# Two passes over the context: keys beside self-attention, then values above LayerNorm 1

**Trace summary.** The page is one execution under the profiler, slowest core; times in us unless marked ns, Lnnn a source line. Parts: engine busy times, 40 slices in busy tenths (PEclk is TensorE's granted clock), DMA queues, the critical chain, the costliest instruction groups (busy, mean ns, idle before and its releaser), DMA issues. The chain is left out here.

```text
span 832.3 us, 12545 instructions
## 1 busy us (share of the span) xinstructions
PE 780.0 (94%) x4006; PEld 656.0 (79%) x4006; DVE 520.8 (63%) x1126; ACT 417.0 (50%) x1579; POOL 367.4 (44%) x331
## 2 busy tenths in 40 slices
PE   5999988699999999999999999999999789589997
PEld 4788866588888888888888888888888668378885
DVE  5665676456566565565565655655567758994636
ACT  5435326465655656556566565565656433112231
POOL 3332344926446355355356346347143469900101
PEclk9999999799999999999999999999999999799999
DMA  9721000201011011011011010010010212200101
GB/s 294 247 55 59 13 25 1 76 26 52 1 52 51 1 52 52 1 52 50 2 50 38 15 52 26 27 51 14 13 52 1 89 64 89 89 0 1 51 1 50
DMA packets 22412, 40.27 MB, mean 48 GB/s; under 512 B 2768, under 2 KB 3152, under 8 KB 22352
## 3 DMA queue, kind: packets, MB, share of 16 engines
q1 hardware_dynamic: 22352, 39.54, 14.8%
HBM read 37.43 MB, written 2.10 MB: 47 GB/s over the span
## 5 line engine op out<-in xcount | busy, mean ns | idle before, releaser
L675 ACT ACTIVATE sx<-sx,neg_max 128x128 f32<-128x128 f32 x256 | 99.8, 391 | 170.1 <-DVE neg_max L912 170.1
L437 POOL TENSOR_TENSOR q_rstd<-q_ms,neghalf 128x4 f32<-128x4 f32 x64 | 64.6, 1010 | 209.7 <-DVE q_ms L894 209.7
L1284 PE MATMUL bank<-wo_hi,at_hi 128*128 128x512 f32 x256 | 106.2, 415 | 4.2 <-DVE at_lo L768 4.2
L1286 PE MATMUL bank<-wo_hi,at_lo 128*128 128x512 f32 x256 | 101.0, 395 | 0.0
L1285 PE MATMUL bank<-wo_lo,at_hi 128*128 128x512 f32 x256 | 100.4, 392 | 0.0
L916 DVE RECIPROCAL rsum<-esum 128x4 f32<-128x4 f32 x64 | 11.4, 179 | 107.7 <-ACT sx L675 107.7
L928 DVE TENSOR_TENSOR x<-x,bank 128x512 f32<-128x512 f32 x64 | 44.0, 687 | 51.9 <-PE bank L1286 51.9
L1248 PEld LDWEIGHTS bank<-k_t,q_t 128*128 128x128 f32 x512 | 68.6, 195 | 8.8 <-issue 2.5
L907 DVE SCALAR_TENSOR_TENSOR sx<-bank,q_rstd,mask_sb 128x128 f32<-128x128 f32 x256 | 71.6, 343 | 5.6 <-POOL q_rstd L437 3.4
L1223 PE MATMUL bank<-wq_hi_a,x_hi 128*128 128x512 f32 x176 | 72.5, 412 | 0.0
L1248 PE MATMUL bank<-k_t,q_t 128*128 128x128 f32 x512 | 69.1, 279 | 3.2 <-issue 2.3
(11 more groups left out here) (175 smaller groups left out, 2088.5 us busy)
## 6 DMA issues: line engine op xcount, KB each, us to landing
raw<-wq_t SPq DMA_DIRECT2D x32, 256.0 KB, 2.8
raw<-wo_t SPq DMA_DIRECT2D x32, 256.0 KB, 2.8
raw<-w SPq DMA_DIRECT2D x24, 256.0 KB, 2.6
kv_raw<-wkv_t SPq DMA_DIRECT2D x16, 256.0 KB, 5.8
cols<-x_cols SPq DMA_DIRECT2D x8, 256.0 KB, 2.7
ctx_raw<-ctx_t SPq DMA_DIRECT2D x8, 256.0 KB, 2.9
rows<-x_rows SPq DMA_DIRECT2D x8, 256.0 KB, 3.1
x<-x_nat SPq DMA_DIRECT2D x1, 2048.0 KB, 11.8
```

The source lines that it names most:

```text
L437: return pool.tensor_tensor(dst, src, neghalf[:, 0:n], ALU.pow)
L675: ins = act.activation(sx[:, h, :], sx[:, h, :], ACT.Exp, bias=neg_max[:, h:h + 1], accum_out=esum[:, h:h + 1])
L1284: pe.matmul(pb[4][:], at_hi[:, h, :], hi, start=(h == 0), stop=False)
L1286: ins = pe.matmul(pb[4][:], at_lo[:, h, :], hi, start=False, stop=(h == R - 1))
```

**Old kernel.**

| | before |
|---|---|
| median of 3 runs (range) | 832.29 us (831.81 to 833.94) |
| the profiled execution's own time, and its span | 834.07 us, 832.3 us |
| TensorE busy | 780.0 us, 94% |
| VectorE busy | 520.8 us, 63% |
| ScalarE busy | 417.0 us, 50% |
| GpSimd busy | 367.4 us, 44% |
| mean granted TensorE clock | 0.978 of full speed |
| key projection, first half of chunk 1, begins | 27.74 us |
| key projection, second half of chunk 7, begins | 120.51 us |
| a 128x512 matmul in a full row at full clock, from start to start | 0.23 us |
| normalisation of one batch of keys on VectorE, 8 instructions | 2.18 us |
| subtraction of a 128x512 rest on VectorE | 0.69 us |
| power -0.5 on GpSimd, 128x8 | 1.64 us |

**Task.**

```python
# x, ctx: 8 batches x 128 tokens x 512, float32
def _L0_attn_ref(x):                      # for each of the 512 columns: attention over the 8 batches
    q = jnp.transpose(x, (2, 0, 1))
    prob = softmax(einsum('lnc,lmc->lnm', q, q) / sqrt(c))
    msg = einsum('lnm,lmc->lnc', prob, q)
    return x + jnp.transpose(msg, (1, 2, 0))
# cross-attention: 32 query heads, 8 key/value heads, head size 128
q = (hidden @ q_proj_w.T)   -> 32 heads;  q = rmsnorm(q, q_norm_w)
k = (ctx @ k_proj_w.T)      -> 8 heads;   k = rmsnorm(k, k_norm_w)
v = (ctx @ v_proj_w.T)      -> 8 heads
out = softmax(q k^T / sqrt(128) + mask) v @ o_proj_w.T
# main
x = _layernorm(x + _L0_attn_ref(x))                 # LayerNorm 1
x = _layernorm(x + _L0_xattn_ref(x, ctx, ...))
x = _layernorm(x + _L0_ffn_ref(x, ...))             # 3 experts of 512x512, two are taken for each batch
```

**Patch.** The chunk is taken apart. A first pass does self-attention, key projections and key normalisation of all 8 batches; a second one does the value projections, from saved splits of the context (`ctx_hl`, all 8 batches). LayerNorm 1, the transposes of x with their splits and the first splits of query weights are issued beside the second pass; batch 7 of the values is projected between the first two query tiles. The first pass starts with batches 0 and 1 interleaved. The key projection's two halves alternate between two pairs of PSUM banks, and `k_raw` is written by VectorE from the bank (two instructions of 128x512 in place of a ScalarE copy and eight VectorE instructions); the squares are written to `junk`. The product of the two norm weights is a column that scales the copy of turned keys on ScalarE. Value weights are loaded and split two slices per chunk in chunks 2 to 5. Each k slice of the first projections waits for its own weight slice. x is loaded in two halves. The loops on the engines are unrolled. The output weights' first split now stands before the first `q_rstd`, three others between the first and the second. Bank 6 takes the product of probabilities and values, banks 2 and 3 the queries.

```diff
+            load_cols(0)
+            load_ctx(0)
+            for n in range(4):
+                load_kv(n)
+            load_ctx(1)
+            load_cols(1)
+            load_rows(0)
+            for n in range(4, 8):
                 load_kv(n)
             one = lambda a: a.rearrange("(a d) -> a d", a=1)
+            col = lambda a: a.rearrange("(d a) -> d a", a=1)
             for dst, src in (
-                (qn_b[:], one(qn_w).to_broadcast([P, P])), (kn_b[:], one(kn_w).to_broadcast([P, P])),
+                (qn_c[:], col(qn_w)), (kn_c[:], col(kn_w)),
...
-                load_kv(n)
-            sp.dma_start(x1[:], x_nat.rearrange("b c l -> c b l")).then_inc(s.x_dma, 16)
-            sp.dma_start(rows[:, 1, :], x_rows[1]).then_inc(s.rows_dma[1], 16)
+            load_ctx(2)
+            load_x(0)
+            load_rows(1)
+            load_cols(2)
+            load_ctx(3)
+            load_x(1)
+            for i in range(2, CH):
+                load_rows(i)
+                if i + 1 < CH:
+                    load_cols(i + 1)
+                if i + 2 < B:
+                    load_ctx(i + 2)
+                if i < 6:
+                    load_kv(4 + 2 * i)
+                    load_kv(5 + 2 * i)
...
-            for m in range(3):
-                split_wq(m)
-            for half in range(2):
+            def ln_rsqrt_half(half):
                 pool.wait_ge(s.ln_var, half + 1)
                 b = slice(4 * half, 4 * half + 4)
                 rsqrt(rstd[:, b], ve[:, b], 4).then_inc(s.ln_rstd, 1)
+
+            split_wq(0)
             keys_rsqrt(B - 1)
+            ln_rsqrt_half(0)
+            split_wq(1)
+            ln_rsqrt_half(1)
+            split_wq(2)
             split_wq(3)
...
-            pool.wait_ge(s.v_saved, 2 * B)
-            pool.wait_ge(s.k_saved, 2 * B)
+            pool.wait_ge(s.a_added, CH)
+            pool.wait_ge(s.k_turned, 2 * B)
+            pool.wait_ge(s.v_saved, B)
             split_v(0, 0)
+            split_wo(0)
             queries_rsqrt(0)
-            for m in range(4):
+            for m in range(1, 4):
                 split_wo(m)
 
...
+            def square_keys(n, i, half):
+
+                act.wait_ge(s.k_projected, n + 1)
+                after(act, s.k_mean, i - 1)
+                after(act, s.k_squared, n)
+                for c in range(4):
+                    ins = act.activation(junk[:, bass.ts(c, P)], pb[K_BANKS[i % 2][half]][:, bass.ts(c, P)], ACT.Square,
+                                         accum_out=k_ss[:, i % 2, 4 * half + c:4 * half + c + 1])
+                ins.then_inc(s.k_squared, 1)
+
...
+            split_kv(0, 4)
+            self_exp(0)
+            split_kv(4, 6)
+            save_probs(0)
+            square_keys(0, 0, 0)
+            split_kv(6, 8)
+            self_exp(1)
+            square_keys(1, 1, 0)
+            square_keys(2, 0, 1)
+            save_probs(1)
+            self_exp(2)
+            square_keys(3, 1, 1)
+            save_keys(0, 0)
+            save_keys(0, 1)
+            for i in range(2, B):
+                square_keys(2 * i, i, 0)
+                save_probs(i)
+                if i < 6:
+                    split_kv(4 + 2 * i, 6 + 2 * i)
+                if i + 1 < B:
+                    self_exp(i + 1)
+                square_keys(2 * i + 1, i, 1)
+                save_keys(i - 1, 0)
+                save_keys(i - 1, 1)
+
+            save_values(0)
+            save_keys(B - 1, 0)
+            save_keys(B - 1, 1)
+            save_values(1)
+            save_values(2)
+            for j in range(3, 7):
+                if j < 6:
+                    save_hi(0, 2 * j - 6, x_hi, X_BANKS[(2 * j - 6) % 4])
+                    save_hi(0, 2 * j - 5, x_hi, X_BANKS[(2 * j - 5) % 4])
+                else:
+                    save_hi(0, 6, x_hi, X_BANKS[2])
+                    save_hi(0, 7, x_hi, X_BANKS[3])
+                save_values(j)
...
             def key_means(i):
-                dve.wait_ge(s.k_raw_done, 3 * i + 3)
-                dve.tensor_scalar(k_ms[:], k_ss[:], 1.0 / P, EPS, ALU.mult, ALU.add).then_inc(s.k_mean, 1)
+                dve.wait_ge(s.k_squared, 3 if i == 0 else 2 * i + 2)
+                after(dve, s.k_rsqrt, i)
+                dve.tensor_scalar(k_ms[:], k_ss[:, i % 2, :], 1.0 / P, EPS, ALU.mult, ALU.add).then_inc(s.k_mean, 1)
 
             def norm_keys(i):
 
                 dve.wait_ge(s.k_rsqrt, i + 1)
-                for c in range(G):
-                    ins = dve.scalar_tensor_tensor(out=k_raw[:, c, :], in0=k_raw[:, c, :], scalar=k_rstd[:, c:c + 1],
-                                                   in1=wqk[:], op0=ALU.mult, op1=ALU.mult)
+                after(dve, s.k_turned, 2 * i)
+                for half in range(2):
+                    g = slice(4 * half, 4 * half + 4)
+                    ins = dve.tensor_tensor(k_raw[:, g, :], pb[K_BANKS[i % 2][half]][:].rearrange("p (g d) -> p g d", g=4),
+                                            k_rstd[:, g].unsqueeze(2).to_broadcast([P, 4, P]), ALU.mult)
                 ins.then_inc(s.k_normed, 1)
 
...
             dve.wait_ge(s.consts, 1)
-            chunk(0, 0, first=True)
+            self_scores(0)
+            split_kv(0, 4)
+            self_probs(0)
+            split_kv(4, 6)
+            self_scores(1)
+            split_kv(6, 8)
+            self_probs(1)
             dve.wait_ge(s.const_dma, 16 * N_CONST_DMA)
-            link(dve.scalar_tensor_tensor(out=wqk[:], in0=qn_b[:], scalar=HEAD_SCALE, in1=kn_b[:],
-                                          op0=ALU.mult, op1=ALU.mult))
-            split_kv(8, 16)
-            chunk(0, 1)
-            with dve.Fori(1, CH // 2) as turn:
-                link.turn(turn - 1, 2 * 5)
-                chunk(turn, 0)
-                chunk(turn, 1)
-            link.leave(CH // 2 - 1)
+            dve.scalar_tensor_tensor(out=wqk[:], in0=qn_c[:], scalar=HEAD_SCALE, in1=kn_c[:],
+                                     op0=ALU.mult, op1=ALU.mult).then_inc(s.wqk_done, 1)
+            key_means(0)
+            add_messages(0)
+            self_scores(2)
+            norm_keys(0)
+            self_probs(2)
+            add_messages(1)
+            for i in range(2, B):
+                key_means(i - 1)
+                if i < 6:
+                    split_kv(4 + 2 * i, 6 + 2 * i)
+                norm_keys(i - 1)
+                if i + 1 < B:
+                    self_scores(i + 1)
+                    self_probs(i + 1)
+                add_messages(i)
+            key_means(B - 1)
...
+            norm_keys(B - 1)
             for b in range(4):
                 ln_apply(1, b)
             for b in range(6, B):
                 ins = dve.bn_stats(bn[:, b, :], x1[:, b, :])
             link(ins)
             ln_first(1)
-            key_means(B - 1)
-            for b in range(4):
-                save_lo(0, b, x_hi, x_lo, X_BANKS[b % 4])
+            save_lo(0, 0, x_hi, x_lo, X_BANKS[0])
+            save_lo(0, 1, x_hi, x_lo, X_BANKS[1])
             for b in range(4, B):
                 ln_apply(2, b)
-            norm_keys(B - 1)
+            for b in range(2, B):
+                save_lo(0, b, x_hi, x_lo, X_BANKS[b % 4])
...
+            def project(hi, lo, i, half, bank_, first):
+
+                for k in range(KT):
+                    if first:
+                        pe.wait_ge(s.kv_lo_done, first + k)
+                    tok, out_c = bass.ts(k, P), bass.ts(half, 512)
+                    pe.matmul(pb[bank_][:], ctx_hl[:, i, 0, tok], hi[:, k, out_c], start=(k == 0), stop=False)
+                    pe.matmul(pb[bank_][:], ctx_hl[:, i, 0, tok], lo[:, k, out_c], start=False, stop=False)
+                    ins = pe.matmul(pb[bank_][:], ctx_hl[:, i, 1, tok], hi[:, k, out_c], start=False, stop=(k == KT - 1))
+                return ins
+
+            def keys(i, half):
+
+                pe.wait_ge(s.ctx_lo_done, i + 1)
+                after(pe, s.k_normed, i - 1)
+                project(wk_hi, wk_lo, i, half, K_BANKS[i % 2][half], 1 + 4 * half if i == 0 else 0).then_inc(s.k_projected, 1)
+
+            def values(i, half):
+
+                if i < 2:
+                    pe.wait_ge(s.k_normed, 7 + i)
+                else:
+                    pe.wait_ge(s.v_saved, 2 * i - 3 + half)
+                project(wv_hi, wv_lo, i, half, K_BANKS[i % 2][half], 9 + 4 * half if i == 0 else 0).then_inc(s.v_done, 1)
...
+            self_scores(0)
+            keys(0, 0)
+            turn_probs(0)
+            self_scores(1)
+            keys(1, 0)
+            keys(0, 1)
+            messages(0)
+            turn_probs(1)
+            self_scores(2)
+            keys(1, 1)
+            messages(1)
+            turn_keys(0, 0)
+            turn_keys(0, 1)
+            for i in range(2, B):
+                keys(i, 0)
+                turn_probs(i)
+                if i + 1 < B:
+                    self_scores(i + 1)
+                keys(i, 1)
```

(271 more changed lines are left out.)

75 lines of the change are left out of this document (20 added, 55 removed).

**Estimate beforehand.** TensorE was taken to bound the context pass. Gains of 4.0 (k_raw), about 5 (pt_lo), 2 (other idle), 2 (start) and 4 (clock), about 17 us, less 4 for the key pass, net 13, gave 819 us, range 810 to 829.

**After the run.** The edit cost 0.74% of the run time.

| | before | after |
|---|---|---|
| median of runs | 832.05 us (831.81 to 833.94) | 838.21 us (837.99 to 839.36) |
| ratio after to before, 95% interval | | 1.0074 (1.0059 to 1.0089) |
| TensorE busy | 780.0 us | 778.9 us |
| VectorE busy | 520.8 us | 496.5 us |
| ScalarE busy | 417.0 us | 409.0 us |

The medians of before and after come from 4 runs each, so before is 832.05 us here. The idle times are 200 us less TensorE's busy time in that stretch. TensorE had the same work; the places where it waits moved.

A forecast was written before the change was run, and what follows sets the result against it.

The forecast's parts named there:

- what bounds the kernel: Context pass: TensorE is the bound, busy all 10.00 us of a late stretch, VectorE 6.97 us; TensorE loses time only at the ends.
- the idle time won at the ends: Start of the kernel and 110 to 170 us: self-attention, LayerNorm and weight splits hidden under projections, 13 us of idle time removed.
- the wait for `k_raw`: TensorE's wait behind k_raw normalisation and LayerNorm 1, in 110 to 120 us: removed, 4.0 us gained.
- the wait for `pt_lo`: TensorE's 6.8 us wait caused by GpSimd's wo splits before the second q_rstd: about 5 us of it removed.
- other idle time around the start of the tile loop: TensorE between 140 and 170 us: some 2 us more of idle time removed.
- 2 at the start of the kernel: First projection waits for one weight slice at a time: perhaps 2 of the 4.9 us wait for wk_lo removed.
- 4 us for the clock: Handover to the tile loop: full clock gives about 4 us, estimated from stretches at 0.64 and 0.85.
- the term for the key pass: First pass: VectorE with round trips paces chunks at 9 to 9.5 us against 8.4 of TensorE; 4 us charged over six chunks.
- The rival: Key pass: VectorE's serial chain takes 11.5 us per chunk, TensorE idles 3 us in six, clock falls; 836 us; slower 0.07.

**Why the prediction was wrong.**

It forecast 819 us (810 to 829) and a net gain of 13 us; the kernel took 838.2 us in place of 832.05.

**The main cause.** The first pass takes eight chunks: self-attention, key projections and key normalisation. In chunks 2 to 5 VectorE's queue holds the rests of two value-weight slices ahead of the key normalisation. These rests wait for ScalarE's copies, which stand behind that same chunk's first key projection. The normalisation, ready for some 6 us, and the next self-attention scores wait behind them; ScalarE's exp waits for the scores, its copy of the turned keys (`k_t`) stands behind the exp, and TensorE waits for the copy: 3.44 us idle in each of four chunks, and a period of 13.6 us. With those rests moved behind the next chunk's probabilities, and nothing else changed, the kernel took 824.2 us, 0.9886 of the kernel before (0.9870 to 0.9903), where the changed kernel was at 1.0074. With ScalarE's copies moved ahead instead it took 825.3 us (0.9905); with the rests moved in two of the four chunks, 833.7 us (0.9990). This one position turns a gain of 1.1% into a loss of 0.7%.

**Right: what bounds the kernel, and the idle time won at the ends.** The prediction took 4.0 us from the wait for `k_raw`, about 5 from the wait for `pt_lo`, 2 from other idle time around the start of the tile loop and 2 at the start of the kernel: 13 us of idle time. (To these it added 4 us for the clock, and set 4 us for the key pass against them.) Outside the new wait for `k_t` TensorE's idle time up to 200 us went from 24.4 to 11.4 us (29.2 less 17.8), which is 13.0. The sum agrees better than its parts: 4.9 us for `pt_lo`, 1.8 at the start, 3.1 for `k_raw`, and 3.2 elsewhere. The values pass runs at full clock with LayerNorm beneath it.

**Wrong: the key pass, priced by sums of work.** The step that failed is the term for the key pass. The prediction took VectorE's busy time per chunk (about 8.1 us by its sum), added round trips, let this pace the pass at 9 to 9.5 us a chunk, and charged 4 us in all over 8.4 us of TensorE work. Measured, VectorE is busy 6.45 us of a period of 13.63, and with the rests late 6.66 us of 9.64. It is near full in neither. The period of 9.64 us comes close to the forecast one, but it is TensorE's own 8.77 us and a wait of 0.87, not VectorE's work. What the prediction left out is the order: the new instruction lists were given, and the place of the rests between means and normalisation on VectorE, and of the copies behind the turned probabilities on ScalarE, could be followed through one chunk. The wait came to 17.8 us of idle time in place of 4, and slow clock on top.

**The rival named the right place with the wrong mechanism.** The strongest way to slower was a serial chain through VectorE of 11.5 us a chunk, 3 us idle in six chunks, 836 us. That its time is near is luck. A chain that is long by itself would not go away by moving two instructions, and it would have held chunk 6 as well. That chunk, without value weights but with all the rest of VectorE's chain, had a wait of 0.87 us; its period of 11.05 us holds the slow clock after the last long wait, and less that (10.18 busy against 8.77) it is 9.64 us.

**The clock gave at one place and took at another.** The prediction booked 4 us of gain from full clock at the handover to the tile loop. From 100 to 200 us the mean granted clock did go from 0.93 to 1.00; no run sizes this gain by itself. From 0 to 100 us it went from 1.00 to 0.93, which the prediction's sum did not have. There each wait of 3.4 us was followed by slow matmuls, one per 0.43 us in place of 0.23, that is the level of 1.2 GHz in place of 2.4. TensorE was busy 10.19 us in a period with the wait, 8.77 us in a steady one without: 1.4 us for the same work. In four chunks that is 5.7 us beside 4 x 2.57 = 10.3 us of idle time (3.44 less 0.87), together 16.0 us; the ratios to before differ by 1.88% or 15.6 us. That the two agree so well is partly luck: over the whole program TensorE's busy times in the two profiled executions, 778.9 and 777.1 us, are only 1.8 us apart, because the kernel with the rests late lost some clock elsewhere (10.40 us busy from 29.2 to 40.5 us, against 8.78 in the chunk behind it).

**What was left of the cost without the blocked queue.** With the rests late, eight waits for `k_t` still cost 7.5 us, 3.5 more than the 4 us that the prediction charged for the whole pass. In steady chunks each is 0.87 us: the two halves of the turned keys share one PSUM bank, so the second waits for ScalarE's 0.69 us copy of the first. This is the likely reason why the repaired kernel gains 1.14% or 9.5 us and not the forecast 13; a kernel without that round trip was not tried.

The Trainium skill says in "PSUM — Partial Sum Buffer", section "Engine vs sequencer instructions", that the queues of ScalarE, VectorE and GpSimd are strict FIFO. The trace agrees: VectorE stayed idle for 6.63 us, up to 48.36 us, with the factor of the normalisation, its next instruction but two, ready since 43.4 us.

**What to carry to other kernels.**

When instructions are put as filler into an in-order queue, ask of each what it waits for, and whether that comes later than what the instruction behind it needs; a filler of 1.3 us cost 4 us a time here. A sum of busy times only bounds a pass from below: walk one turn of the loop with the order on every engine, and look for a ring that comes back to the engine that should be the bound. Where a stage is split in two, less work per turn covers each ring: beneath the 8.8 us of TensorE work in a chunk of this first pass, a ring of 13.6 us set the pace. Beneath the 13.4 us that an undivided chunk took in the kernel before it would hardly show; that is an estimate from the two lengths, and was not run.

**What the runs showed of the hardware.**

A rest of a 128x512 tile, two operands in SBUF, took 683 to 687 ns on VectorE in all eight cases in the kernel with the rests late, and 681 to 692 ns in the changed kernel; in neither was GpSimd splitting beside it. In the kernel where ScalarE's copies came early and the rests met GpSimd's splits it took 693 to 1757 ns (median 1521), and the subtraction in a split on GpSimd took 1.60 us in place of 1.28. The two slow each other.

The Trainium skill has a rule for this in "SBUF — State Buffer", section "SBUF: two separate sides": a VectorE instruction with two SBUF inputs and a GpSimd instruction that reads SBUF take turns at one pair of ports, whole instructions at a time. The trace fits it, in order and roughly in size. The subtraction on GpSimd that ran from 41.72 to 43.32 us began while a rest was under way, until 42.18, and took 0.32 us more than elsewhere. The next rest began at 42.11 and took 1.76 us, 1.07 more than by itself: it ended at 43.87, 0.55 us after the GpSimd instruction. Whether whole instructions exclude each other was not tested apart from this.
